# Layernorm on one core: the means of squares of sixteen pairs in one accumulator, one root and one reciprocal for all

### What is the reference?

```python
def _layernorm(x, axis=-1, eps=1e-05):
    m = jnp.mean(x, axis=axis, keepdims=True)
    v = jnp.var(x, axis=axis, keepdims=True)
    return (x - m) / jnp.sqrt(v + eps)
...
    h = h + _L0_attn_ref(_layernorm(h, axis=-1), ...)
    h = h + _L0_ffn_ref(_layernorm(h, axis=-1), ...)
...
    h = h + _L3_attn_ref(_layernorm(h, axis=-1), ...)
    h = h + _L3_ffn_ref(_layernorm(h, axis=-1), ...)
```

### Which lines change?

All units accumulate into one tile: a weight matrix that is 1/128 in eight columns and zero in the rest puts unit u into rows 8u to 8u+7 of each pair's 32 rows. One root and one reciprocal follow for all sixteen pairs. The spread selects a row with a matrix `pick`, made anew in each call by VectorE. Every spread signals by itself, and each of the scalings waits for its own; the last spreads have a filler matmul after every second one. The number of fillers changes too.

```diff
--- before.py
+++ after.py
@@ -294,25 +294,31 @@
+
     N = 2 * SEQ
-    PAIRS, BANKS, IDLE = 4, 3, 4
+    PAIRS, BANKS, IDLE = 4, 3, 6
     UNITS = len(units)
-    ROWS = P // PAIRS
+    ROWS, OWN = P // PAIRS, P // 16
     with ExitStack() as ctx:
         sb = lambda name, shape: ctx.enter_context(nc.sbuf_tensor(f"{tag}_{name}", shape, F32))
         ps = lambda name, shape: ctx.enter_context(nc.psum_tensor(f"{tag}_{name}_ps", shape, F32))
         cent = [sb(f"cent{u}", [P, PAIRS, N]) for u in range(UNITS)]
         sq = [sb(f"sq{s}", [P, PAIRS, N]) for s in range(2)]
-        std = [sb(f"std{u}", [P, N]) for u in range(UNITS)]
+        std = sb("std", [P, N])
         first = sb("first", [P, 1])
+        mean_rows = sb("mean_rows", [P, 2 * ROWS - OWN])
+        row = sb("row", [P, 4])
+        pick = sb("pick", [P, 4, P])
         cent_ps = [ps(f"cent{s}", [P, 512]) for s in range(BANKS)]
         var_ps = ps("var", [P, 512])
         rstd_ps = [ps(f"rstd{k}", [P, 512]) for k in range(PAIRS)]
         mean_made, cent_act, cent_ve, sq_act, sq_pool, var_made, std_made, rstd_made, spread_made, normed_made = core.norm_sems
-
-        unit0 = core.norms
+        cleared, rows_set, row_made, pick_made = core.norm_set_sems
+
+        unit0, call = core.norms, core.norm_calls
         pair0, half0 = PAIRS * unit0, PAIRS // 2 * unit0
         core.norms += UNITS
+        core.norm_calls += 1
         pair = lambda u, k: PAIRS * units[u] + k
         of_pair = lambda n: core.h[:, n * N:(n + 1) * N]
@@ -331,44 +337,49 @@
                                   start=True, stop=True).then_inc(mean_made, 1)
                 def variances(u):
+                    if u == 0:
+                        pe.wait_ge(rows_set, call + 1)
                     pe.wait_ge(sq_act, half0 + 2 * (u + 1))
                     pe.wait_ge(sq_pool, half0 + 2 * (u + 1))
-                    if u:
-                        pe.wait_ge(std_made, unit0 + u)
+                    at = ROWS - OWN * (u + 1)
                     for k in range(PAIRS):
-                        mm = pe.matmul(var_ps[k * ROWS:(k + 1) * ROWS, 0:N], core.mean_mat[:, 0:ROWS], sq[u % 2][:, k],
-                                       start=True, stop=True)
+                        mm = pe.matmul(var_ps[k * ROWS:(k + 1) * ROWS, 0:N], mean_rows[:, at:at + ROWS], sq[u % 2][:, k],
+                                       start=(u == 0), stop=(u == UNITS - 1))
                     mm.then_inc(var_made, 1)
-                def spread(u):
-                    pe.wait_ge(rstd_made, unit0 + u + 1)
-                    for k in range(PAIRS):
-                        if u:
-                            pe.wait_ge(normed_made, pair0 + PAIRS * (u - 1) + k + 1)
-                        rows = slice(k * ROWS, (k + 1) * ROWS)
-                        mm = pe.matmul(rstd_ps[k][:, 0:N], core.first_row[rows, :], std[u][rows, :], start=True, stop=True)
-                    mm.then_inc(spread_made, 1)
+                def spread(u, k):
+                    n = PAIRS * u + k
+                    if n >= PAIRS:
+                        pe.wait_ge(normed_made, pair0 + n - PAIRS + 1)
+                    rows = slice(k * ROWS, (k + 1) * ROWS)
+                    pe.matmul(rstd_ps[k][:, 0:N], pick[rows, u], std[rows, :], start=True, stop=True).then_inc(spread_made, 1)
                 def idle(times):
-                    pe.wait_ge(std_made, unit0 + UNITS)
                     for _ in range(times):
                         pe.matmul(var_ps[:, N:N + P], core.w["ident"][:], core.w["ident"][:], start=True, stop=True)
-                for u in range(UNITS + 2):
-                    if u < UNITS:
-                        means(u, range(0, 2))
-                    if 1 <= u <= UNITS:
+                for u in range(UNITS):
+                    means(u, range(0, 2))
+                    if u:
                         variances(u - 1)
-                    if u < UNITS:
-                        means(u, range(2, PAIRS))
-                    if u >= UNITS:
-                        idle(IDLE)
-                    if u >= 2:
-                        spread(u - 2)
-                idle(2 * IDLE)
+                    means(u, range(2, PAIRS))
+                variances(UNITS - 1)
+                pe.wait_ge(std_made, call + 1)
+                idle(IDLE)
+                pe.wait_ge(pick_made, call + 1)
+                pe.wait_ge(rstd_made, call + 1)
+                for u in range(UNITS):
+                    for k in range(PAIRS):
+                        spread(u, k)
+                        if u and k % 2:
+                            idle(1)
+                idle(IDLE)
             @block.gpsimd
             def _(pool):
+                pool.memset(mean_rows[:], 0.0).then_inc(cleared, 1)
+                pool.wait_ge(cleared, call + 1)
+                pool.memset(mean_rows[:, ROWS - OWN:ROWS], 1.0 / P).then_inc(rows_set, 1)
                 if gaps is not None:
                     pool.memset(gaps, 0.0)
                 for u in range(UNITS):
@@ -382,7 +393,8 @@
             @block.scalar
             def _(act):
-                def centre(u):
+                act.activation(first[:], core.eps[:], ACT.Sqrt)
+                for u in range(UNITS):
                     for k in range(0, PAIRS, 2):
                         n = PAIRS * u + k
                         act.wait_ge(mean_made, pair0 + n + 1)
@@ -390,55 +402,33 @@
                             act.wait_ge(var_made, unit0 + u - 1)
                         act.activation(sq[u % 2][:, k], cent_ps[n % BANKS][:, 0:N], ACT.Square).then_inc(sq_act, 1)
                         act.activation(cent[u][:, k], cent_ps[n % BANKS][:, 0:N], ACT.Copy).then_inc(cent_act, 1)
-
-                def root(u):
-                    act.wait_ge(var_made, unit0 + u + 1)
-                    act.activation(std[u][:], var_ps[:, 0:N], ACT.Sqrt, bias=core.eps[:, 0:1]).then_inc(std_made, 1)
-
-                act.activation(first[:], core.eps[:], ACT.Sqrt)
-                for u in range(UNITS):
-                    centre(u)
-                    if u:
-                        root(u - 1)
-                root(UNITS - 1)
+                act.wait_ge(var_made, unit0 + UNITS)
+                act.activation(std[:], var_ps[:, 0:N], ACT.Sqrt, bias=core.eps[:, 0:1]).then_inc(std_made, 1)
             @block.vector
             def _(ve):
-                def centre(u):
+                if ve_first is not None:
+                    ve_first(ve)
+                ve.tensor_reduce(row[:], core.w["ident"][:].rearrange("p (g i e) -> p e i g", g=4, i=4)[:, 0], AX.X, ALU.add).then_inc(row_made, 1)
+                for u in range(UNITS):
                     for k in range(1, PAIRS, 2):
                         n = PAIRS * u + k
                         ve.wait_ge(mean_made, pair0 + n + 1)
                         ve.tensor_copy(cent[u][:, k], cent_ps[n % BANKS][:, 0:N]).then_inc(cent_ve, 1)
-
-                def reciprocal(u):
-                    ve.wait_ge(std_made, unit0 + u + 1)
-                    ve.reciprocal(std[u][:], std[u][:]).then_inc(rstd_made, 1)
-
-                def scale(u):
-                    ve.wait_ge(spread_made, unit0 + u + 1)
+                ve.wait_ge(row_made, call + 1)
+                ve.tensor_copy(pick[:], row[:].unsqueeze(2).broadcast_to([P, 4, P])).then_inc(pick_made, 1)
+                ve.wait_ge(std_made, call + 1)
+                ve.reciprocal(std[:], std[:]).then_inc(rstd_made, 1)
+                for u in range(UNITS):
                     ve.wait_ge(cent_act, half0 + 2 * (u + 1))
                     ve.wait_ge(cent_ve, half0 + 2 * (u + 1))
                     for k in range(PAIRS):
+                        ve.wait_ge(spread_made, pair0 + PAIRS * u + k + 1)
                         x = cent[u][:, k].rearrange("p (b n) -> p b n", n=SEQ)
                         r = rstd_ps[k][:, 0:N].rearrange("p (b n) -> p b n", n=SEQ)
                         for out, cols in pieces(pair(u, k)):
                             op = ve.tensor_tensor(out, x[:, :, cols], r[:, :, cols], ALU.mult)
                         op.then_inc(normed_made, 1)
-
-                if ve_first is not None:
-                    ve_first(ve)
-                centre(0)
-                if UNITS > 1:
-                    centre(1)
-                reciprocal(0)
-                for u in range(UNITS):
-                    if u + 2 < UNITS:
-                        centre(u + 2)
-                    if u + 2 == UNITS:
-                        reciprocal(u + 1)
-                    scale(u)
-                    if u + 2 < UNITS:
-                        reciprocal(u + 1)
 def project_heads(nc, core, tag, conv, q_all, k_all, v_all, cleared, qbd, send_queries):
@@ -2209,7 +2199,8 @@
         core = Core()
         core.keep = ctx.enter_context
         core.stage_sems = []
-        core.norms = 0
+        core.norms, core.norm_calls = 0, 0
```

(1 more changed line is left out.)

### What did one profiled run look like?

How to read it: one execution, slowest core, us unless ns; L and a number is a source line. 1 busy time by engine, 2 the same in 40 slices (tenths; PEclk the granted TensorE clock), 3 DMA queues, 4 the chain that set the end, 5 groups by cost and what they waited for, 6 DMA issues and landing times. The chain is left out here.

```text
span 2076.1 us, 42572 instructions
## 1 busy us (share of the span) xinstructions
PE 1648.1 (79%) x15116; PEld 1160.8 (56%) x15116; DVE 1561.1 (75%) x4036; ACT 1358.1 (65%) x3313; POOL 624.2 (30%) x948
## 2 busy tenths in 40 slices
PE   4799998997666666666668798877777799999996
PEld 1488884444632222333325465666666578888874
DVE  4656666876779889898884756899999555655556
ACT  2258874444049999999995212499999466666643
POOL 2135554553320000000001301276666333333322
PEclk8899999998788988888889999999999899999998
DMA  5000002010000000000000000000000000000001
GB/s 160 5 9 16 14 10 102 31 31 1 1 6 1 1 1 1 1 1 1 1 1 1 1 2 1 6 10 10 10 11 9 1 1 1 1 2 1 1 1 46
DMA packets 29011, 26.68 MB, mean 13 GB/s; under 512 B 11170, under 2 KB 23120, under 8 KB 28672
## 3 DMA queue, kind: packets, MB, share of 16 engines
q1 hardware_dynamic: 27360, 22.26, 3.6%
q0 software_dynamic: 864, 1.43, 0.3%
q10 hardware_dynamic: 576, 0.26, 0.0%
HBM read 16.96 MB, written 2.34 MB: 9 GB/s over the span
## 5 line engine op out<-in xcount | busy, mean ns | idle before, releaser
L1508 ACT ACTIVATE f_value<-f_at 128x9024 f32<-128x9024 int16 x62 | 472.2, 7711 | 1.8 <-DVE f_at L1538 1.8
L1488 PE MATMUL f_sum_ps<-f_value,f_cols 128*32 128x282 f32 x4096 | 312.6, 467 | 179.5 <-ACT f_value L1508 170.2
L1488 PEld LDWEIGHTS f_sum_ps<-f_value,f_cols 128*32 128x32 f32 x4096 | 146.5, 126 | 345.0 <-ACT f_value L1508 184.9
L373 POOL MEMSET normed<- 128x32 f32 (+2 forms) x5 | 0.7, 148 | 603.6 <-POOLq L69 507.5
L1526 DVE TENSOR_SCALAR f_angle<-normed,w_a_wq,w_a_wk 128x2256 int16<-128x2256 f32 x128 | 180.1, 1449 | 0.7 <-PEq L319 0.7
L820 PE MATMUL f_s_ps<-f_k_all,f_qbd 128*128 128x141 f32 x576 | 97.1, 307 | 76.2 <-ACT f_prob L904 72.5
L2026 ACT ACTIVATE a_prob<-a_s_ps,a_negmax 128x141 f32<-128x141 f32 x288 | 105.5, 376 | 76.0 <-DVE a_negmax L2061 75.2
L1904 POOL TENSOR_TENSOR a_prob<-a_prob,a_rinv 128x384 f32<-128x384 f32 x96 | 79.6, 830 | 243.3 <-DVE a_rinv L2073 243.3
L820 PEld LDWEIGHTS f_s_ps<-f_k_all,f_qbd 128*128 128x128 f32 x576 | 77.9, 197 | 98.6 <-ACT f_prob L904 62.8
L1534 DVE TENSOR_SCALAR f_at<-f_angle 128x4512 int16<-128x4512 int16 x64 | 85.5, 1335 | 39.2 <-ACT f_value L1508 38.1
L2081 DVE COPY a_pt_rest<-a_rest_ps 13x128 f32<-13x128 f32 x288 | 81.2, 282 | 39.7 <-PE a_rest_ps L1962 35.7
(11 more groups left out here) (399 smaller groups left out, 4422.9 us busy)
## 6 DMA issues: line engine op xcount, KB each, us to landing
m_w<-in_m_w SPq DMA_DIRECT2D x16, 256.0 KB, 2.9
m_share<-expert_share SPq DMA_DIRECT2D x8, 512.0 KB, 9.1
f_qbd<-f_q_all SPq DMA_DIRECT2D x256, 8.8 KB, 1.8
a_qbd<-a_q_all SPq DMA_DIRECT2D x128, 17.6 KB, 1.9
out_h<-h SPq DMA_DIRECT2D x4, 564.0 KB, 2.8
tok_x<-in_x SPq DMA_DIRECT2D x4, 512.0 KB, 13.0
h<-in_txt POOLq DMA_DIRECT2D x1, 1232.0 KB, 12.3
w_f_we<-in_f_we SPq DMA_DIRECT2D x1, 1024.0 KB
```

Of the source, the lines that this page charges most:

```text
L1488: mm = pe.matmul(sum_ps[j % 2][q][32 * p:32 * (p + 1), 0:N], cols[:, j, r, cs], value[k % 2][:, 2 * (1 - cs) + i, t0:t0 + N], start=(r == ...
L1508: act.activation(value[k % 2][:], at[k % 2][:], ACT.Sin, bias=-math.pi, scale=STEP).then_inc(value_made, 2)
```

### How fast was the old version?

| | us |
|---|---|
| median of three runs | 2077.3 |
| profiled execution, its own time | 2077.88 |
| its span | 2076.1 |
| PE busy | 1648.1 (79%) |
| DVE busy | 1561.1 (75%) |
| ACT busy | 1358.1 (65%) |
| in the fourth layer's first layernorm (begins before 1633.76): means of two pairs, PE L330 | 1.22 |
| centre copy of a pair, DVE L411 | 0.45 |
| square of a pair, POOL L379 | 0.66 |
| means of squares of a unit, PE L339 | 0.68 |
| root of a unit, ACT L396 | 0.50 |
| reciprocal of a unit, DVE L415 | 1.92 |
| scaling of a pair, DVE L425, median of one | 0.44 |

### What did the forecast say?

TensorE and VectorE were taken to alternate as the layernorm's limit, each call ending with TensorE's fillers. Seven calls at 1.0 us more, less 0.5, gave about 6.5 us: 2084 us, range 2078 to 2092, slower 0.70.

### Did it help?

New time over old: 1.0423, so slower.

The changed kernel is slower: 2164.5 us (median of four runs, 2161.3 to 2169.2) against 2076.9 us for the kernel before, a ratio of 1.0423 with a 95% interval of 1.041 to 1.0436. In a second set of runs of the same two kernels it was 1.0324 (1.0274 to 1.0374); that comparison leaves out one run of 2172.2 us, over 1.5% above the fastest of its set. The profiled execution took 2161.3 us, its span is 2159.5 us.

A forecast was written before the change was run, and what follows sets the result against it.

The forecast's parts named there:

- the removed reciprocals: Each four-unit layernorm call: three of four reciprocals (1.9 us each) go, giving 2.4 us by the shorter chain.
- eight more scalings behind it: Large layernorm call: scalings of the first two units now wait for the one reciprocal, spending the 2.4 us given.
- my sum: One large layernorm call: reciprocal ready at 1648.45, scalings end about 1654.9, TensorE ends near 1655.9, 0.9 us later.
- New small operations: Small operations that the change adds: they fall into idle time.
- pacing: Large calls: single spreads with fillers between may need more than two scalings' 0.72 us; 0 to 1 us per call.
- the later end: End of a large layernorm call: TensorE's last fillers end near 1655.9, 0.9 us later than before.
- sixteen scalings: Large layernorm call, behind the reciprocal: 0.36 us each, ending at about 1654.9, 0.3 us later than before.
- the clock: TensorE in the layernorm: a lower clock before the spreads would stretch fillers and spreads too; no size given.
- The end of the call: Large layernorm call: last spread waits for twelfth scaling (1653.5), then 0.6 us and 14 filler passes at 0.128 us.
- The call with one unit: The one layernorm call of a single unit: has fewer fillers and should gain about 0.5 us.

### Why the prediction missed

The forecast of "slower" was right, its size was not: 2084 us, at most 2092, against 2164.5.

**What held.** I said that the removed reciprocals bring the one that is left to its end 2.4 us earlier, and that eight more scalings behind it use that up. In the changed kernel the reciprocal ended 12.9 us after the first accumulation (12.7 by my sum), in all seven large layernorms alike, 2.2 us earlier than the last one before (2.5 in one of them). New small operations cost little: a row of four in 0.18 us, the copy of the selecting matrix in 0.42 us, both while VectorE had nothing else.

**The step that failed: pacing.** I allowed 0 to 1 us a call for spreads made one by one with fillers between them, entered about 0.1 of it in the sum (1.0 us a call, of which 0.9 was the later end), and took sixteen scalings to need 5.84 us. They needed 11.5 us on average, from 14.0 to 25.5 us after the first accumulation. That is the main cause of the slowdown: TensorE, cut by fillers and at half clock, delivered two pairs every 1.96 us (1.09 at the full clock) where VectorE needs 0.81. Against my sum a large call ended 7.7 us later on average: 0.7 us in the first scaling, 5.6 in the scalings, 1.4 in the last fillers. With the fillers between the spreads taken out, and nothing else, the kernel took 2103.6 us instead of 2164.5, and the seven large layernorms lost 25.8 us instead of 57.3; the other 25 us or so of the gain lie in a stage that was not changed (below). I had read the price of one spread from a group of four that ran together, and not asked what a 128-row filler does in the middle: two pairs then cost 0.74 us, as much as four without it (0.76). The Trainium skill, TensorEngine Tiling (Array Packing), "Key Properties", says that tiles of the array work independently and that a switch of the tiling mode drains TensorE. By that rule each filler between spreads does so; the 0.74 us for two against 0.76 us for four agree with it, though no run here shows the drain itself.

**The term that was only named: the clock.** I wrote that a lower clock would stretch fillers and spreads, and gave it no time. It fell in every large call: 78.7 of the 97.0 us between first scaling and end of call were at half clock, and the spreads of two pairs took 1.31 us instead of 0.74, a filler 0.80 instead of 0.49. In the kernel before it was 17.1 of 98.2 us, in three of the seven calls; I had looked at the clock in two calls, and two others lost 6.8 us each to the low level. With spreads of 128 rows, everything else as in the change (the output is then another), low clock in that stretch shrank to 1.0 us and the kernel took 2107.5 us, though two such spreads take 1.12 us, more than two of 32 rows at the full clock. With 32-row spreads and no filler between them the clock was at half for 52.7 of 64.6 us, the same four fifths. So the clock fell with the 32-row spreads, with or without fillers in between. Why it fell in so much more of the time than before the change, when the spreads had 32 rows too, no run settles. Fillers put between the last spreads of the kernel before show the two terms apart: 1.3 us more in a call that kept its clock in both kernels, 6.7 and 6.9 us in the two in which it then fell. The Trainium skill, TensorE: Matmul & The Clock Gate, "What's actually happening", has the gate set by how busy TensorE was recently. The profile's busy share does not measure that: it read 6.70 of 6.70 us at the half clock with 32-row spreads and 8.70 of 8.70 us at the full clock with 128-row ones.

**The end of the call.** I put the last fillers 1.0 us behind the last scaling, at the full clock. They ended 2.4 us behind it, because they ran at half clock (3.36 us for 14 passes), and the next stage waits for them: its first matmul came 0.3 us later.

**What I left out: a stage that was not changed.** The stage behind the layernorm called a2 lost 25.3 us, since its retrieval loop ran 61 us at half clock. It mixes 32-row matmuls and 128-row fillers in each step, as the changed spreads do. The loss is not tied to the merged reciprocal: it was 28.1 us in a trace of the kernel before with only fillers put between spreads, 11.9 us in a second trace of the changed kernel, 4 us with 128-row spreads and at most 0.4 in the two traces with fewer fillers between spreads. No timed run of the kernel before, of eighteen, is long enough to hold it (2074.9 to 2080.7 us). Each of the two kernels with fewer fillers has one run of four some 30 us above the other three, and no trace shows where. Sixteen more fillers ahead of the loop did not prevent the loss (31.1 us, their own time included). What in the changed layernorms makes it likelier stays open.

**The call with one unit** was to gain 0.5 us and lost 1.0; 12.9 of its 13.8 us were at half clock, 6.7 of 12.7 before. In another trace with the same layernorm code it had 3.4 us of low clock and took 10.6 us, so the clock, to which I gave no time, outweighs the 0.5 us.

**The rest.** Without the fillers in between, the seven calls still lose 25.8 us. By the trace this is the first scaling 1.2 us later than in my sum (14.5 against 13.3), scalings at 7.0 instead of 5.8 us, and 12 filler passes behind the last spread of which many run at half clock (2.93 us in one call). No run separates these.

### What carries over to other kernels?

Matmuls that use different row groups of the array ran in each other's time here only while they stood next to each other, so keep full-height fillers out from between them. Do not expect that to bring the clock back; here it did not. Do not read the clock off TensorE's busy share: look at the granted clock of the stretch, and give a merge that leaves TensorE with small matmuls the price at both levels. And when work is gathered behind one late operation, count all that then stands in line behind it, fillers that end the stage included.

### What did the runs show of the hardware?

- TensorE can be busy without a gap and stay at 1.2 GHz. With 32-row spreads and 128-row fillers in turn the clock fell and stayed at half (1.96 us for two pairs and a filler, low for 78.7 of 97.0 us); with 32-row spreads alone it was low for 52.7 of 64.6 us; with spreads of 128 rows in the same places it stayed at 2.4 GHz (1.18 us, low for 1.0 us). More rows made the kernel 57 us faster by the medians (2164.5 to 2107.5 us).
- A loop of such a mix can run at either level for a long time: 61 us at 0.50 in one trace of the changed kernel, 29 us at 0.50 and then 45.7 us at 1.00 in another trace of the same code. Entering it at the full clock, after 7.04 us of nothing but 128-row fillers, did not hold it there.
- Seven runs of the changed kernel lie anywhere from 2136.1 to 2169.2 us, where eighteen of the kernel before lie within 6 us. Two traces of the changed kernel differ by 13.4 us in the stage with that loop and by 10.2 us in their spans.
